# A four-layer sequence model with routed experts: the first layer's tiles run between the first two groups, groups are formed in sorted order, and v is made in three products

## The chip, the cores and the metric

The kernel runs on one core of one Trainium2 chip. The metric is device time in microseconds (us) of one execution; lower is better. The core's engines are named as in the profile: PE (TensorE, matrix products and transposes), PEld (its weight loads, beside the products), DVE (VectorE), ACT (ScalarE), POOL (GpSimd) and SP (SyncE, which here only issues transfers). Each engine works through its own list of instructions in order, and semaphores order the engines among each other. Every engine's list is written out by hand.

## The reference, cut to what matters

There are 64 sequences of 64 tokens with 256 features. Four layers follow one another:

```
# layer 0, one of three branches per sequence (condition 0, 1 or 2)
out_nr  = gelu(x @ w1_nr  + b1_nr)  @ w2_nr  + b2_nr
out_tsr = gelu(x @ w1_tsr + b1_tsr) @ w2_tsr + b2_tsr
out_sr  = gelu(gelu(x @ w1_sr + b1_sr) @ w2_sr + b2_sr) @ w3_sr + b3_sr
x = layernorm(x + out_of_the_condition) * gamma + beta
# layer 1, an adapter whose 64x64 matrix is chosen per sequence
h = gelu(x @ down_W.T + down_b);  h = h @ expert_W[domain].T + expert_b[domain] + domain_emb[domain]
x = layernorm(h @ up_W.T + up_b + x) * ln_gamma + ln_beta
# layer 2, a transformer block with a bias per sequence and a mask
x = ln(x) * (1 + scale) + shift                     # scale, shift from the sequence's timestep
q, k, v = x @ Wq + bq, x @ Wk + bk, x @ Wv + bv     # 16 heads of 16
x = x + softmax(q @ k / 4 + attention_bias, masked) @ v @ Wo + bo
x = x + gelu2((ln(x) * g2 + beta2) @ W1 + b1) @ W2 + b2
# layer 3, normalisation over features, then over tokens, a style per sequence, 8 experts
h = style(norm_over_tokens(layernorm(x)));  the two best of 8 experts per token, with softmax gates
y = sum over the two of gate * (relu(h @ exp_w1[e] + exp_b1[e]) @ exp_w2[e] + exp_b2[e]);  out = x + y
```

The result is float32. Products that need more than the fast fp32r format gives are made as three products of high and low parts: high by high, high by low, low by high.

## The kernel before, in words

**First layer.** The 64 sequences are sorted by their condition, each class is filled up to a multiple of four, and 18 tiles (NR) of four sequences, 256 tokens, are worked through. A tile's round on PE is: the products with w1 (`r_up`), the transposes of the next tile's x (`r_xT`) and of the tile before (`r_turn`), the products with w2 (`r_mid`), and for the tile before those with w3 (`r_down`). ACT makes the GELUs, DVE the high parts (a cast to fp32r), POOL the low parts of the hidden rows (`rh_l`, a subtraction), on which `r_mid` waits by the semaphore `rh_split`. POOL also builds x plus the second bias row of the class (`r_x`). The weights of a tile's class are copied from `w1cat`, which holds high and low parts, into `w1now`. The normalised rows go to a DRAM tensor `x1n`, to the place of the original sequence. The x tiles have two buffers; SP asks for tile t+2 once tile t is used up. The tables of all later layers are loaded and prepared between tiles 0 to 9 (the `setup` entries).

**Groups.** Then 8 groups (NG) of 8 sequences in their original order, 512 tokens, go through four streams of steps: A (layer 1 and q, k, v), B (attention), D (feed-forward), C (layer 3 up to the ranks of the experts). In round i, A works on group i, B on i-1, D on i-2 and C on i-3, and the list `ORDER` interleaves their steps on every engine. PE's eight result banks are shared out by `FILLS`: four to A and D, four to B and C. Group 0's A steps run alone, after the first layer's last tile; round 1 has A and B, round 2 A, B and D. SP loads a group's x from `x1n`, its attention bias (eight transfers of 256 KB), and stores the block's result `xres` to the DRAM tensor `sums`.

**The drain and the experts.** The last steps of D and C stand in the list `DRAIN`, together with the loads of the experts' second weights and their splits into high and low parts (`high2` on ACT, `low2` on DVE, in the order `SPLIT`). Each token's two rows are scattered to its experts' rows; then 71 tiles of 128 rows go through their expert, and their rows are added to `sums` by indirect transfers.

Of the kernel before, what the change touches and what calls it, by code (L numbers as in the profile page):

```python
# [33 lines left out]
P = 128  # L34
# [32 lines left out]
         ("C.hr", NG - 2), ("C.ge", NG - 2), ("D.n4", NG - 1), ("C.rk", NG - 2), ("C.h4", NG - 1), ("C.tok", NG - 1),  # L67
         ("C.scat", NG - 2), ("C.hf", NG - 1), ("C.lg", NG - 1), ("C.ge", NG - 1), ("C.hr", NG - 1), ("C.rk", NG - 1),
         ("C.scat", NG - 1)]
SPLIT = [0, 1, 2, 3, 6, 4, 5, 7]  # L70
# [33 lines left out]
RN = RT // P  # L104

class Units:
# [4 lines left out]
    def __init__(self, units, banks, filled, read_by, end=NG):  # L111
        self.units, self.banks, self.filled_sem, self.read_by = units, banks, filled, read_by
        self.end = end
        self.at = {u[0]: k for k, u in enumerate(units)}

# [20 lines left out]
    def wait_free(self, pe, i, name):  # L136

        k, last = self.at[name], {}
# [58 lines left out]
def build(nc, t):  # L197

    ctx = ExitStack()
    with ctx:  # L200
# [16 lines left out]
        x1n = dram("x1n")  # L217

# [20 lines left out]
        brow = mspace[:, 0:3 * D].rearrange("p (c n) -> p c n", n=P)  # L239
        browt = mspace[:, 3 * D:4 * D]  # L240
# [5 lines left out]
        ctile = sb("ctile", [P, 3, 3])  # L246
        cpos = sb("cpos", [B, 4])
        seqs = sb("seqs", [1, 2, NSLOT], I32)
        tcls = sb("tcls", [1, 3, NR], I32)
        b1t = sb("b1t", [P, 2, 4])  # L250
        mcolt = sb("mcolt", [P, RN])
# [4 lines left out]
        bsel1 = sb("bsel1", [A1, B])  # L256
        widx = sb("widx", [1, B], I32)
# [3 lines left out]
        tok = sb("tok", [P, TT])  # L261
# [52 lines left out]
        with ExitStack() as first_part:  # L314
            rsb = lambda name, n, dt=F32: sb(name, [P, n * 512], dt, first_part)
            r_ins, r_high, r_outs, r_w1, r_raw, r_w1_low, route = (
                rsb("r_ins", 7), rsb("r_high", 4, F32R), rsb("r_outs", 3), rsb("r_w1", 10, F32R), rsb("r_raw", 5),
                rsb("r_w1_low", 2, F32R), rsb("r_route", 1))
        mslot = route[:, 0:3 * NSLOT].rearrange("p (k s) -> p k s", k=3)
        mval, mlin = (route[:, 216 + k * NSLOT:216 + (k + 1) * NSLOT].rearrange("p (n j) -> p n j", j=2) for k in range(2))  # L320
        mcol = route[:, 360:360 + 2 * RN * NR].rearrange("p (k n) -> p k n", k=2)
        cslot = route[0:B, 440:440 + NSLOT // 2].bitcast(BF16)

        rx_in = cut(0, 1024, [2, RN, D], r_ins)
        ru = cut(2, 512, [RN, D], r_ins)
        rx_b = cut(3, 1024, [2, RN, D], r_ins)
        rh_f = cut(5, 1024, [4, RT], r_ins)
        rh_h, rh_l = (cut(k, 1024, [4, RT], r_high) for k in (0, 2))
        rg_f = cut(0, 512, [DC, RT], r_outs)
        ry = cut(1, 1024, [2, RN, D], r_outs)  # L330
        w1cat = [cut(k, 2048, [2, 8, P], r_w1) for k in (0, 4)]
        w1now = [cut(8, 1024, [2, 4, P], r_w1), cut(0, 1024, [2, 4, P], r_w1_low)]
        w2raw0 = cut(0, 2560, [10, D], r_raw)
        early = gsb("early", [P, NE * FC * D])

        whigh, wlow = (gsb(n, [P, 12 * D], F32R) for n in ("whigh", "wlow"))
        both = lambda a, n: [w[:, a * D:a * D + 2 * n].rearrange("p (k n) -> p k n", k=2) for w in (whigh, wlow)]
        wq, wk, wf1 = both(0, D), both(2, D), both(4, FF)
# [5 lines left out]
        wv, wo = (wat[:, k * 512:(k + 1) * 512].rearrange("p (k n) -> p k n", k=2) for k in range(2))  # L344
        wff = gsb("wff", [P, 8 * D])
# [4 lines left out]
        with ExitStack() as first_part:  # L350
            w2hi, w2lo = (sb(n, [P, 12, D], F32R, first_part) for n in ("w2hi", "w2lo"))
# [1891 lines left out]
```

## Time and profile before

| | us |
|---|---|
| median of 3 runs | 1498.71 (1495.31 to 1500.89) |
| the profiled execution's own time | 1501.2 |
| its span, first to last instruction | 1499.2 |
| PE busy | 1244.4 (83%) |
| DVE busy | 848.1 (57%) |
| ACT busy | 625.9 (42%) |
| POOL busy | 544.6 (36%) |

The rows further down come from that one profiled execution. Its span is 2.0 us shorter than its time, and the time is 2.5 us above the median of the runs. Busy times of PE are those of pipelined products, whose records overlap. The clock is the mean granted clock of PE in a stretch as a share of 2.4 GHz; it has two levels, 1.2 and 2.4 GHz. A row of the timeline gives the start, the length, and in brackets the idle time before it with what ended it.

### The profile page before, as it was taken

How to read it: one execution, taken by the hardware profiler on the slowest of the kernel's cores; microseconds unless marked ns; L12 is line 12 of the kernel's file. 1: busy time of each engine (PE TensorE's matmuls, PEld its weight loads, DVE VectorE, ACT ScalarE, POOL GpSimd, SP SyncE). 2: the span in 40 equal slices, each digit the busy share in tenths (PEclk: the TensorE clock that was granted, in tenths of full speed). 3: DMA queues.
4: the chain of work that ended last, by engine and by line, in shares of the span. 5: the costliest groups of instructions: out<-in, count | busy, mean ns of one | idle time of the engine just before them, and what ended most of it. 6: DMA issues, size and time to landing. Idle time of an engine off the chain costs nothing.

```text
span 1499.2 us, 33339 instructions
## 1 busy us (share of the span) xinstructions
PE 1244.4 (83%) x9974; PEld 1048.7 (70%) x9975; DVE 848.1 (57%) x2150; ACT 625.9 (42%) x1338; POOL 544.6 (36%) x636
## 2 busy tenths in 40 slices
PE   3598783385989898989899897539999999999993
PEld 3587773153657575756565665339999999999993
DVE  6577774335456858585848574644445444444451
ACT  3355551132747373737364545413333333333331
POOL 4478682213132242434334223332323333233232
PEclk9799996578999999999999998759999999999997
DMA  7311115022223232323204108166666666666664
GB/s 167 92 45 50 42 47 82 27 42 29 43 30 57 29 86 29 85 28 69 43 29 69 43 1 267 59 161 210 183 205 199 187 208 191 194 207 185 203 202 131
DMA packets 152217, 159.57 MB, mean 106 GB/s; under 512 B 81248, under 2 KB 130904, under 8 KB 151960
## 3 DMA queue, kind: packets, MB, share of 16 engines
q1 hardware_dynamic: 132584, 132.56, 32.4%
q0 software_dynamic: 13616, 17.78, 5.8%
q10 hardware_dynamic: 5952, 8.40, 2.0%
q8 instruction: 36, 0.59, 0.2%
q14 instruction: 29, 0.24, 0.1%
HBM read 130.97 MB, written 31.92 MB: 109 GB/s over the span
## 4 chain that ended last, share of the span: by engine, by line
PE 61%; DVE 12%; issue 4%; POOL 3%; ACT 3%; DMA 1%; SPq 1%; POOLq 0%; DVEq 0%; ACTq 0%
PE banks_b L1101 13%; PE banks_a L671 11%; PE banks_a L1088 9%; PE banks_b L1088 8%; PE banks_a L847 4%; PE banks_a L754 3%; PE banks_b L671 2%; PE banks_b L792 2%; PE banks_b L779 1%; PE banks_b L863 1%; DVE more L1590 1%; ACT early L1135 1%; PE banks_a L1076 1%; PE banks_b L771 1%; DVE sc L1519 1%
## 5 line engine op out<-in xcount | busy, mean ns | idle before, releaser
L1101 PE MATMUL banks_b<-w2high,hid_h 128*128 x568 | 166.5, 293 | 0.0
L1101 PE MATMUL banks_b<-w2high,hid_l 128*128 x568 | 160.7, 283 | 0.0
L1101 PE MATMUL banks_b<-w2low,hid_h 128*128 x568 | 160.6, 283 | 0.0
L1135 ACT ACTIVATE hid<-banks_a,b1c 128x128 f32<-128x128 f32 x288 | 82.2, 368 | 181.6 <-PE banks_a L1088 181.6
L1135 ACT ACTIVATE hid<-banks_b,b1c 128x128 f32<-128x128 f32 x280 | 79.9, 369 | 150.1 <-PE banks_b L1088 150.1
L2205 POOL DMA_INDIRECT sums<-ys,idxc x71 | 118.8, 1673 | 55.9 <-POOL idxc L2202 51.2
L1088 PE MATMUL banks_a<-xsT,w1slot 128*128 128x128 f32 x1152 | 136.4, 278 | 0.0
L1088 PEld LDWEIGHTS banks_a<-xsT,w1slot 128*128 128x128 f32 x1152 | 133.8, 195 | 0.0
L1088 PE MATMUL banks_b<-xsT,w1slot 128*128 128x128 f32 x1120 | 130.8, 275 | 0.0
L1088 PEld LDWEIGHTS banks_b<-xsT,w1slot 128*128 128x128 f32 x1120 | 128.2, 192 | 0.0
L847 PE MATMUL banks_a<-late,wff 128*128 128x512 f32 x256 | 123.7, 642 | 1.5 <-ACT early L1135 1.5
L2202 POOL CAST idxc<-sc 128x1 uint32 (+1 forms) x71 | 14.5, 205 | 268.3 <-DMA sums<-ys,idxc 246.1
L2003 DVE COPY xsT<-banks_a 128x256 f32<-128x256 f32 x71 | 30.1, 424 | 143.5 <-PE banks_a L1076 143.5
L1101 PEld LDWEIGHTS banks_b<-w2low,hid_h 128*128 128x128 f32 x568 | 108.6, 191 | 0.0
L1101 PEld LDWEIGHTS banks_b<-w2high,hid_h 128*128 128x128 f32 x568 | 108.5, 191 | 0.0
L1101 PEld LDWEIGHTS banks_b<-w2high,hid_l 128*128 128x128 f32 x568 | 108.5, 191 | 0.0
L2102 POOL TENSOR_TENSOR sc<-sc,smx 128x1024 f32<-128x1024 f32 x32 | 60.2, 1901 | 131.8 <-DVE smx L1525 131.8
L847 PEld LDWEIGHTS banks_a<-late,wff 128*128 128x128 f32 x256 | 52.0, 208 | 63.4 <-issue 60.8
L2017 DVE TENSOR_TENSOR hid_l<-hid,hid_h 128x512 fp32r<-128x512 f32 x142 | 91.4, 684 | 0.0
L2027 DVE TENSOR_TENSOR ys<-banks_b,b2rows 128x256 f32<-128x256 f32 x71 | 30.1, 425 | 82.4 <-PE banks_b L1101 42.5
L1135 ACT ACTIVATE late<-banks_a,colv 128x512 f32<-128x512 f32 x80 | 54.2, 706 | 52.2 <-PE banks_a L671 50.6
L1558 DVE TENSOR_TENSOR dlow<-late,dhigh 128x512 fp32r<-128x512 f32 x16 | 11.1, 692 | 111.7 <-ACT dhigh L1135 111.7
(383 smaller groups left out, 3033.7 us busy)
## 6 DMA issues: line engine op xcount, KB each, us to landing
w1slot<-L_cond_exp_w SPq DMA_DIRECT2D x71, 1024.0 KB, 5.0
early<-fside_Bx16xSxS SPq DMA_DIRECT2D x64, 256.0 KB, 5.4
xs<-rows_in SPq DMA_DIRECT2D x71, 129.0 KB, 4.4
w2raw<-L_cond_exp_w SPq DMA_DIRECT2D x8, 1024.0 KB, 13.2
r_ins<-x SPq DMA_DIRECT2D x72, 64.0 KB, 2.1
early<-x1n SPq DMA_DIRECT2D x8, 512.0 KB, 4.0
sums<-xres SPq DMA_DIRECT2D x8, 512.0 KB, 5.9
x1n<-xmT ACTq DMA_DIRECT2D x36, 64.0 KB, 2.0
```

Source lines behind the costliest of these rows:

```text
L671: last = mm(o, a, b, start=(k == 0), stop=(k == len(pairs) - 1))
L754: last = mm(o, xmT[:, k, b * S:(b + 2) * S], wv[:, k, :], start=(k == 0), stop=(k == 1))
L792: last = nc.tensor.transpose(ub.bank(f"pt{duo}{k}")[:, m * P:(m + 1) * P], sc[:, n // 8, 2 * (n % 8):2 * (n % 8) + 2, :].rearrange("p a b ...
L847: last = mm(ua.bank(f"g{c}"), wf2[:, k, ck(c)], fT[:, k, :], start=(k == 0), stop=(k == FC - 1))
L1088: last = mm(bank8(2 + 2 * k + h)[:, ck(f % 4)], w1slot[k][:, c, ck(f)], xsT[:, k, ck(c)], start=(c == 0), stop=(c == 1))
L1101: last = mm(bank8(6 + k)[:, 0:D], h[:, k, f, :], w[:, bass.ds(e * FC + f, 1), :].rearrange("p a n -> p (a n)"), start=(f + n == 0), stop=( ...
L1135: return nc.scalar.activation(out, src, func, **kw)
L2003: cp(xsT[:, k, :], bank8(k)[:, 0:D]).then_inc(sem("xsT_copied"), 1)
L2017: tt(hid_l[:, k, at, :], hid[:, k, at, :], hid_h[:, k, at, :].bitcast(F32), ALU.subtract)\
L2027: after(tt(ys[:, k, :], bank8(6 + k)[:, 0:D], b2rows[:, bass.ds(e, 1), :].rearrange("p a n -> p (a n)"), ALU.add), "y_biased", t_ + 1)
L2102: g.tensor_tensor(sc[:, pr, :, :], sc[:, pr, :, :], wide, ALU.subtract)\
L2205: g.indirect_dma_start(out=sums, out_offset=bass.IndirectOffsetOnAxis(ap=idxc[:, k:k + 1], axis=0), in_=ys[:, k, :], in_offset=None, compu ...
```

## The change

**Interleaved start.** The first layer's rounds are no longer a loop followed by group 0. A list `RAMP` writes out the order, on every engine, of the tiles' parts (a: `r_up`; b: `r_turn` of the tile before and `r_xT` of the next; c: `r_mid`; d: `r_down` of the tile before), of the table preparations (S) and of the steps of A for groups 0 and 1 and of B for group 0. Tiles 0 to 5 stand alone, `A.x1` of group 0 comes before tile 6, and round 2 follows behind the list. A function `ramp_banks` works out which result bank each part uses and who had it before.

**Groups in sorted order.** A group is now eight neighbours in the sorted order of the sequences, so that group 0 needs only the first tiles. The permutation is computed in `setup_perm`, and with it the per-sequence indices; the mask is gathered by POOL into a DRAM tensor and loaded from there; biases and `sums` are addressed through `permi`, so that a group's store is eight transfers of 64 KB in place of one of 512 KB.

**First layer's operands.** The x tiles have five buffers and are updated in place. The second bias row enters as a product of ones with a table of three bf16 parts (`b2tab`, built by POOL in `setup_b2`), at the start of parts c and d, in place of POOL's `r_x`. The raw w1 is kept, and `r_w` makes the high part on ACT and the low part on DVE for each tile. The feed-forward's first weights take the raw w1's place in SBUF, are loaded behind tile 16's stores and split at S18; its second weights are loaded after the last tile.

**v** is made by three fp32r products of high and low parts for seven of the eight pairs of sequences. **The drain** has another order of steps and of splits, and the experts' second biases are loaded behind the first two tiles' rows.

The diff, cut to its core:

```diff
 DRAIN = [...,
-         ("C.hr", NG - 2), ("C.ge", NG - 2), ("D.n4", NG - 1), ("C.rk", NG - 2), ("C.h4", NG - 1), ("C.tok", NG - 1),
-         ("C.scat", NG - 2), ("C.hf", NG - 1), ...]
-SPLIT = [0, 1, 2, 3, 6, 4, 5, 7]
+         ("D.n4", NG - 1), ("C.hr", NG - 2), ("C.rk", NG - 2), ("C.h4", NG - 1), ("C.tok", NG - 1), ("C.ge", NG - 2),
+         ("C.scat", NG - 2), ("C.hf", NG - 1), ...]
+SPLIT = [0, 1, 2, 3, 4, 6, 7, 5]
...
+RAMP = ["X0 S20", "a0 b0 c0 d0 S0", "a1 b1 c1 d1 S1", "a2 b2 c2 d2 S2", "a3 b3 c3 d3 S3", "a4 b4 c4 d4 S4",
+        "a5 b5 c5 d5 S5",
+        "A.x1:0 a6 A.dn:0 b6 c6 A.ex:0 d6 S6 A.up:0 a7 b7 A.r1:0 c7 d7 S7 A.n1:0 a8 b8 c8 A.s2:0 d8 S8 A.n2:0",
+        "a9 b9 A.x2:0 c9 d9 S9 A.q:0 a10 A.k:0 b10 A.v0:0 c10 A.v1:0 d10 S10",
+        "B.s0:0 a11 A.x1:1 b11 c11 B.e0:0 A.dn:1 B.m0:0 d11 B.t0:0 A.ex:1 a12 b12 B.s1:0 A.up:1 c12 d12 B.p0:0 A.r1:1",
+        "a13 B.e1:0 b13 A.n1:1 B.m1:0 c13 B.t1:0 d13 a14 A.s2:1 b14 c14 B.p1:0 A.n2:1 d14 a15 B.o:0 b15 c15 A.x2:1 d15",
+        "a16 A.q:1 b16 c16 A.k:1 d16 a17 b17 A.v0:1 c17 d17 a18 b18 A.v1:1 c18 d18 a19 S18 c19 B.r2:0 B.n3:0"]
...
# SP
+            sp.wait_ge(sem("mask_gathered"), 16)
+            sp.dma_start(maskp, mgat).then_inc(sem("mask_moved"), 16)
+            for t_ in range(NR):
+                if t_ == 4:
+                    wait_stored((3,))
+                    sp.dma_start(xin, x1n_v[:, 0:TT, :]).then_inc(sem("x_loaded"), 16)
+                if t_ > 0 and t_ + 4 < NR:
+                    load_x(t_ + 4)
+                store_n(t_)
...
+                if t_ == 16:
+                    sp.wait_ge(sem("rw_low"), NR)
+                    sp.dma_start(raw(0, FF), kview("L2_cond_W1")).then_inc(sem("wf1_loaded"), 16)
+            sp.wait_ge(sem("ry_ready"), NR)
+            sp.dma_start(wf2, kview("L2_cond_W2")).then_inc(sem("wf2_loaded"), 16)
+            wait_stored(range(NR - 3, NR))
...
             def store_x(i):
                 sp.wait_ge(sem("xres_ready"), i + 1)
-                sp.dma_start(sums_v[:, part(i, TT), :], xres[:, :, :]).then_inc(sem("x_stored"), 16)
+                for b in range(GB):
+                    q = sp.value_load(permi[0:1, part(i, GB, b, 1)], min_val=0, max_val=B - 1)
+                    sp.dma_start(sums[bass.ds(q * S, S), :], xres[(b % 2) * S:(b % 2 + 1) * S, b // 2, :])\
+                        .then_inc(sem("x_stored"), 16)
...
# PE
+                parts = [(x[:, k, :], w[:, k, :]) for x, w in ((thigh, wvs[0]), (thigh, wvs[1]), (tlow, wvs[0])) for k in range(2)]
...
-                            if b + 1 < GB:
-                                last = mm(o, xmT[:, k, b * S:(b + 2) * S], wv[:, k, :], start=(k == 0), stop=(k == 1))
+                        if b + 1 < GB:
+                            for k, (x, w) in enumerate(parts):
+                                last = mm(o, x[:, b * S:(b + 2) * S], w, start=(k == 0), stop=(k == len(parts) - 1))
...
+            def r_c(t_):
...
+                if t_ == 0:
+                    pe.wait_ge(sem("w_split"), 1)
+                    pe.wait_ge(sem("b2tab_ready"), 1)
+                wait_bank("U", t_)
+                mm(bank8(BANK_OF["U", t_]), ones[0:3, :], b2_row(at[0][0]), start=True, stop=False)
...
# DVE
-                cp(w1now[1], w1cat[1][:, :, bass.ds(e, 4), :].bitcast(F32)).then_inc(sem("rw_low"), 1)
+                v.wait_ge(sem("rw_high"), t_ + 1)
+                tt(w1now[1], w1raw[:, :, bass.ds(e, 4), :], w1now[0].bitcast(F32), ALU.subtract).then_inc(sem("rw_low"), 1)
...
# POOL: r_x is gone; before tile 0's bias column and low parts stands
+            def setup_b2():
...
+                follow(g.tensor_copy(blimb[0], braw))
+                follow(g.tensor_tensor(bleft, braw, blimb[0], ALU.subtract))
+                for out, at in parts:
+                    last = g.tensor_scalar(out, blimb[0][:, at], ident[0:3, 0:1], None, ALU.mult)
+                follow(last)
+                for m in (1, 2):
+                    follow(g.tensor_copy(blimb[0], bleft))
+                    follow(g.tensor_tensor(bleft, bleft, blimb[0], ALU.subtract))
+                    follow(g.tensor_scalar(blimb[1], blimb[0], ident[0:3, m:m + 1], None, ALU.mult))
+                    for out, at in parts:
+                        last = g.tensor_tensor(out, out, blimb[1][:, at], ALU.add)
```

## Rows read from the trace of the kernel before

**Rows 1.** Stages: length; busy PE, PEld, DVE, ACT, POOL; PEclk, DMA share, GB/s.

```profile
48.30:242.00 193.70, 158.50 (x1197) 151.75 (x1198) 144.50 (x306) 98.89 (x199) 131.04 (x140) 0.93 0.16 43
242.00:265.00 23.00, 1.66 (x9) 1.60 (x9) 5.16 (x11) 1.09 (x2) 3.29 (x9) 0.50 0.85 134
265.00:384.20 119.20, 73.38 (x537) 51.22 (x537) 45.64 (x102) 33.66 (x58) 26.36 (x32) 0.74 0.16 27
0.00:386.10 386.10, 249.19 (x1841) 218.06 (x1842) 220.91 (x503) 148.62 (x284) 183.59 (x223) 0.85 0.27 61
```

**Rows 2.** The same view of one steady group round.

```profile
527.88:606.91 79.03, 72.14 (x572) 49.10 (x570) 54.26 (x144) 42.39 (x69) 29.28 (x30) 0.96 0.27 55
```

**Rows 3.** Waits of PE from 48 to 242 us: total us, times, longest.

```profile
PE banks_a L1005 <- POOL r_high L2146: 31.2, 16, 4.4
```

**Rows 4.** Timeline of PE in the first layer: start, length, operation.

```profile
48.33 1.12 PE L966 MATMUL banks_a<-ident,r_ins 128*128 128x128 f32 x4 [11.79 <-DMA r_ins<-x]
...
56.34 0.50 PE L979 MATMUL banks_a<-thigh,r_w 128*128 128x256 f32 x2
...
98.55 0.38 PE L1005 MATMUL banks_a<-w2hi,r_high 128*128 x1 [0.56 <-POOL r_high L2146]
...
103.26 0.32 PE L941 MATMUL banks_b<-late,sc 32*64 32x64 f32 x2
103.52 0.51 PE L979 MATMUL banks_a<-thigh,r_w 128*128 128x256 f32 x2
...
106.49 0.60 PE L966 MATMUL banks_a<-ident,r_ins 128*128 128x128 f32 x4
...
108.45 0.38 PE L1005 MATMUL banks_a<-w2hi,r_high 128*128 x1 [0.93 <-POOL r_high L2146]
```

**Rows 5.** Timeline of PE in rounds 2 and 3: mask products, then v.

```profile
406.87 1.02 PE L771 MATMUL banks_b<-mspace,identb 128*128 128x512 bf16 x4
...
449.35 6.21 PE L754 MATMUL banks_a<-wat,xmT 128*128 128x256 f32 x28
455.48 1.09 PE L758 MATMUL banks_a<-wat,xmT 128*64 128x256 f32 x8
```

**Rows 6.** Groups of POOL, 0 to 36 us: busy us, mean ns.

```profile
L2136 POOL TENSOR_SCALAR r_ins<-mspace,mcolt 128x256 f32<-128x256 f32 x4 | 3.9, 985 | 0.2
...
L2140 POOL TENSOR_TENSOR r_ins<-r_ins 128x512 f32<-128x512 f32 x2 | 2.5, 1274 | 0.2
```

**Rows 7.** Groups of DVE, 99 to 235 us.

```profile
L1836 DVE CAST r_w_low<-r_w 128x1024 fp32r x12 | 9.3, 773 | 0.0
...
L1907 DVE TENSOR_TENSOR wlow<-hrow,whigh 128x2048 fp32r<-128x2048 f32 x1 | 2.3, 2273 | 0.0
```

**Rows 8.** Groups of ACT, 99 to 235 us.

```profile
L1135 ACT ACT_TABLE_LOAD x5 | 6.4, 1283 | 2.6 <-PE banks_a L979 2.5
```

**Rows 9.** Timeline of SP's transfers: issue start, length.

```profile
164.51 4.63 SPq L521 DMA_DIRECT2D r_ins<-x  x4
```

**Rows 10.** Transfers by line: count, KB each, median us from issue to landing.

```profile
early<-x1n SPq DMA_DIRECT2D x8, 512.0 KB, 4.0
...
x1n<-xmT SPq DMA_DIRECT2D x36, 64.0 KB, 2.0
...
hrow<-L_cond_W ACTq DMA_DIRECT2D x1, 1024.0 KB, 5.1
wff<-L_cond_W SPq DMA_DIRECT2D x1, 1024.0 KB, 9.1
```

**Rows 11.** Timeline of POOL in the drain.

```profile
922.88 2.94 POOL L2108 TENSOR_TENSOR t_rstd<-t_var,mhalf 128x16 f32<-128x16 f32 x1
...
962.26 4.88 POOL L2108 TENSOR_TENSOR t_rstd<-t_var,mhalf 128x16 f32<-128x16 f32 x1 [10.71 <-DVE t_var L1581]
```

**Rows 12.** Timeline of PE in the drain, group 7's way to the feed-forward.

```profile
908.30 1.06 PE L687 MATMUL banks_b<-ident,more 128*128 128x128 f32 x8 [1.87 <-ACT hrow L1135]
...
914.46 1.97 PE L696 MATMUL banks_a<-ident,more 128*128 128x128 f32 x8 [4.76 <-ACT more L1135]
```

More of the change, by code:

```diff
@@ L136, in wait_free @@
     def wait_free(self, pe, i, name):
+        if isinstance(i, int) and (i, name) in self.before:
+            for semaphore, value in self.before[i, name]():
+                pe.wait_ge(semaphore, value)
+            return
         k, last = self.at[name], {}
@@ L400, in build @@
         raw = lambda a, n: hspace[:, a * D:a * D + 2 * n].rearrange("p (k n) -> p k n", k=2)
-        raw_qk = [xres[:, 2 * k:2 * k + 2, :] for k in range(2)]
         vec = sc[:, 0, 0:2, :].rearrange("p a b -> p (a b)")
@@ L1051, in _ @@
-            for c in range(DC):
-                for k in range(2):
-                    last = mm(PS[:, c:c + 1], wo[:, k, ck(c)], col("L2_cond_bv", k), start=(k == 0), stop=(k == 1))
-            last.then_inc(sem("setup_filled"), 1)
-            pe.wait_ge(sem("ry_ready"), NR)
-            for s in ORDER:
-                if s[0] == "A" and s in steps:
-                    steps[s](0)
+            ramp(steps, {"X": r_xT, "a": r_a, "b": r_b, "c": r_c, "d": r_d,
+                         "S": lambda n: setup[n]() if n in setup else None})
@@ L1059, in _ @@
             pe.wait_ge(sem("setup_read"), 9)
-            pe.wait_ge(sem("l3_loaded"), 16)
-            rounds(steps, 1, "AB")
             rounds(steps, 2, "ABD")
@@ new lines, in r_x, with r_a @@
+                v.wait_ge(sem("rx_high"), t_ + 1)
+                tt(rx_l, tiles(PX(t_)), rx_h.bitcast(F32), ALU.subtract).then_inc(sem("rx_split"), 1)
+            def r_a(t_):
+                if 1 <= t_ <= NR:
+                    v.wait_ge(sem("ru_copied"), 2 * t_)
+                    row = rx[:, (t_ - 1) % NBUF, :, :]
+                    for n in range(RN):
+                        last = stt(row[:, n, :], ru[:, n, :], mcol[:, part(t_ - 1, RN, n, 1)], row[:, n, :], ALU.mult, ALU.add)
+                    last.then_inc(sem("r_mixed"), 1)
+                if t_ >= 2:
+                    v.wait_ge(sem("r_rstd"), t_ - 1)
+                    stt(rnb[:, :], rmv[:, :, 0], -1.0, rrs[:, :], ALU.mult, ALU.mult).then_inc(sem("rnb_ready"), 1)
+                if t_ < NR:
+                    for p in range(2):
+                        at = slice(2 * p, 2 * p + 2)
+                        v.wait_ge(sem("rh_ready"), 2 * t_ + (p + 1))
+                        cp(rh_h[:, at, :], rh_f[:, at, :]).then_inc(sem("rh_high"), 1)
@@ L1944, in _ @@
-            rounds(steps, 1, "AB")
+            ramp(steps, {"X": lambda t_: r_x(t_) or setup_w2(), "a": r_a, "b": r_b, "c": r_c, "d": r_d,
+                         "S": lambda n: [f() for f in setup.get(n, ())]})
             rounds(steps, 2, "ABD")
```

899 lines of the change are left out of this document (463 added, 436 removed).

## Prediction

> **What bounds the kernel now.** I read the page first (its slices split the span in three), then the busy times by stage, TensorE's waits and timeline, and last the other queues of the stages that the diff touches.
>
> The span has three parts: a start, up to 386.1 us, where the second layer's feed-forward of group 0 (`D.h3`) begins; six group rounds and their drain, to about 1000 us; the expert tiles after it. The expert tiles are TensorE's own (the page's slices show it busy nearly throughout), and the diff leaves them alone. A steady group round takes 79.0 us with TensorE busy for 72.1, 91% [rows 2]. The start is the loose part: of its 386.1 us TensorE is busy for 249.2, at a granted clock of 0.85 [rows 1]. The reader is to see three holes in it. In the first layer's 18 tiles TensorE works 158.5 of 193.7 us [rows 1]; 31.2 us of the rest is one wait, for GpSimd's low part of the hidden rows, 16 times [rows 3], and 11.8 us more goes in one wait for the third tile's x [rows 4]. Then TensorE does almost nothing for 23 us (1.7 us busy), while the first layer's last rows are stored and loaded again, and then it is busy 73.4 of 119.2 us at a clock of 0.74, since groups 0 and 1 have nothing beside them [rows 1]. So the start is bound by chains between engines, and work from another chain put into the holes is worth time until an engine is full.
>
> **The change, part by part.** I build the new start in four pieces and compare its end with 386.1.
>
> *Up to tile 6.* Tiles 0 to 5 still run without a group beside them. Removed: the x wait of 11.8 us, since five buffers let the third tile's x be asked for before the large tables. Added: a table of second-layer biases in three bf16 parts on GpSimd (`setup_b2`), ahead of the first tile's `b1t` and low parts. It handles 2304 elements per partition in scalar products, 3840 in sums and 2304 in copies; at 985 ns per 256 and 1274 ns per 512 (the copies taken at the sums' rate) that is 8.9 + 9.6 + 5.7 = 24 us [rows 6]. These operations have 3 partitions and partly bf16 where the rows have 128 and fp32, so this is an estimate, 18 to 26. It starts when the bias rows land, near 15 us, and ends near 38; ScalarE's first GELU waits for it, behind that the whole of tile 0. Tile 0's middle products, then at about 40 instead of 29, put tile 2's start near 56, where it is now (56.3 [rows 4]): the gain is paid back. Vector's longer slot and permutation setup (some 25 small operations) lies under that wait and costs nothing; without it, it would be about 5 us. From 56.3 to tile 6 at 103.5 [rows 4] the chain stays, GELU, cast, low part, so the wait mostly stays too. GpSimd is freed of 12 scalar products and as many sums and copies in every 12 tiles, which helps a little, and each tile gains two bf16 products of 512 columns, priced by the four of 0.24 us that start at 406.87 [rows 5]: 0.5 us. Tile 6 at 102, ends 95 and 110.
>
> *The wait for group 0's x.* Before `A.x1` of group 0, tile 3 must be normalised, stored and read back. The normalisation comes in the middle of round 5, when TensorE has some 4 us of that round left; then two stores at 1.16 us each to issue [rows 9], 2.0 us to land and 4.0 us for the load [rows 10] make 8.3, with the load's own issue about 9. Plus 5, ends 0 and 10. The 23 us hole is gone.
>
> *Twelve tiles with two A passes and one B pass between them.* TensorE's work: middle and down products 98.55 to 103.26, up 103.52 to 106.49, transposes 1.0, which is 8.7 us a tile [rows 4], with the bias products 9.2, times 12 = 110. A twice and B once are the 73.4 busy us of rows 1; times their clock of 0.74 that is 54 us at full clock (without overlap of records, by single steps, I get 57). Sum 165. Vector is nearly as full: 144.5 us in the 193.7 of the tiles, 7.6 per tile, so 91 for twelve, plus 45.6 for the passes [rows 1], plus 0.4 per tile because the low part of the weights is now a subtraction of 1024 columns (half of 2.27 us) in place of a copy of 0.77 [rows 7]: 141. Engines work in order, so neither fills up: the tiles alone reach 82% (158.5 of 193.7 [rows 1]), the steady rounds 91% [rows 2]. I take 85%, nearer to the tiles, since twelve tiles of the same chain are in it: 165/0.85 = 194; ends 181 (91%) and 221 (75%). ScalarE gets exps among GELUs, which each need a table load of 1.28 us [rows 8]: four more loads, 5.1 us, off the path while ScalarE has half its time free. The Trainium skill ("ScalarE: Activation LUTs", Table sets: the hidden batching unit) wants activations batched by set and gives about 2.7 us per load with its drain, which speaks against this interleave: four loads would be 11 us by it, 5.1 by the trace, and nothing in the sum unless they fall on the path.
>
> *The end of the start.* The feed-forward's first weights now load only after tile 16's stores (SyncE's step 16), as they take the place of the first layer's raw weights. After that normalisation come two stores (2.3 us [rows 9]), the load of 1 MB (5.1 to 9.1 [rows 10]), ScalarE's high part (some 2), Vector's low part (2.27 [rows 7]). `setup_f1` stands before `B.r2` on Vector and before `B.n3` on ScalarE, so group 0's statistics and normalisation wait behind it, then take some 5.3 us more (from 908.30 and 0.9 to 914.46 in the drain [rows 12]), and only then `D.h3` runs. From the last tiles TensorE has 7 us of work left: it waits about 15 to 19 us, I take 17, ends 8 and 25. Group 1's bias load comes after this on SyncE; the chunks of `D.f1` cover it, and without them it would add some 4 us.
>
> Sum: 102 + 5 + 194 + 17 = 318 against 386.1, minus 68.
>
> *v in three products.* Before, 7.1 us per group (449.35 to 455.48 and 1.02 [rows 5]). Seven of eight sequence pairs now take 6 fp32r products in place of 2 fp32 ones: 42 at the 0.124 us of the 24 products in 106.49 minus 103.52 [rows 4] is 5.2, the last 1.0 stays. That is minus 0.9 per group; for groups 2 to 7 between 0 and minus 6, as waits on `C` steps can take some back: minus 4.
>
> *The drain.* `D.n4` of group 7 moves ahead of group 6's exp with its table load, which shortens the way to `C.h4` by about 1.5 us (1.28 of it in rows 8; the row copies that it also passes must still be done before `C.h4` gets its second bank); one weight split leaves its place beside GpSimd's power, which took 4.88 us there and 2.94 without [rows 11]: minus 1.9. Together minus 3.5, ends 0 and minus 6.
>
> *At nothing:* the eight stores of 64 KB per group for one of 512, at 1.16 us each [rows 9] 9.3 us on SyncE in a round of 79, where the next writer of `xres` comes a round later; the bias loads through `permi` (same count and size); the mask through GpSimd's gather (needed by group 0's scores, long after); the expert biases loaded behind the first rows (needed only by the first output). Without their cover each would cost single microseconds.
>
> Total minus 75.5: the profiled execution's own time is 1501.2, so 1425.7; it lies 2.5 above the median of the runs, so **1423**.
>
> **Rivals.** *Denser overlap*: the fill reaches the steady rounds' 91% and the weights' wait half hides: minus 13 and minus 9 gives about 1400. For it: two full chains instead of one. Against: Vector and TensorE both near full, in order.
> *Hardly any overlap*: twelve tiles at the 9.9 us of now (98.55 to 108.45 [rows 4]) and the passes' 119.2 us [rows 1] one after the other, 238 instead of 194: 1467. Every wait of a group step stands in the queue ahead of a tile's step on GpSimd and Vector; still faster, since the 23 us hole is gone.
> *SyncE's queue becomes the bound (slower)*: x of tile t+4 is asked for only behind the landing of tile t-1's stores, and mask, bias and x of the groups stand in the same queue. Two stores and four loads issue in 7 us [rows 9], with two landings of 2.0 [rows 10] that is 11, and two rounds of 9.9 less 4 us leave 16. If the queue came late by 5.8 us for each of the 13 tiles 5 to 17, the gain is eaten; at 8 us it is 1527. Against it: SyncE is mostly idle in the tiles now.
>
> **How the numbers follow.** Forecast 0.62 (1405 to 1442), denser 0.20, hardly any overlap 0.13, queue 0.05. The range leaves out the outer half of the dense and the outer third of the loose case and the queue: 1385 to 1462. No change means within 0.5%, 7.5 us, about what a measurement of this kernel can tell. Faster 0.94, same 0.02, slower 0.04.
>
> **What the profile after would show.** Right: group steps between the tiles' steps; no hole of 20 us before `A.x1`; `D.h3` near 318 us after a TensorE wait of 10 to 20 us that ends with the new weights' chain; TensorE's wait for the first GELU near 38 us; v near 6.2 us. Wrong: tile 6 starting after 110, a fill well under or over 194 us, or x loads on the path of tiles 5 to 17.

## The result and the profile after

| | before | after |
|---|---|---|
| median | 1498.83 us (4 runs) | 1476.67 us (4 runs, 1473.43 to 1479.34) |
| ratio to before, 95% interval | | 0.9854, 0.9826 to 0.9881 |
| profiled execution: time, span | 1501.2, 1499.2 | 1479.34, 1477.6 |
| PE, DVE, ACT, POOL busy | 1244, 848, 626, 545 | 1253, 868, 622, 489 |

Faster by 22 us, as to the sign, but by less than a third of the 75.5 us forecast, and outside its range. Four marks in both traces show where the gain lies. `D.h3` of group 0 starts at 374.9 us in place of 386.1: 11.2 us. From there to the first product of the last group's feed-forward (919.17 before, 901.61 after) it is 6.4 us less, from that to the first expert tile's transposes (999.84, 978.12) 4.2 less, and the expert tiles take the same, 499.4 and 499.5. So the rounds and the drain gave 3 us more than the 7.5 us forecast, and the start gave 11 in place of 68. (The profiled execution is the slowest of the four; a run below with the same start reached `D.h3` at 367.8.)

The stages of the start in the profile after, in the columns of [rows 1]; the fill, from `A.x1` of group 0 to the last tile, once whole and once in three parts:

```profile
56.00:115.20 59.20, 47.10 (x331) 41.73 (x331) 43.26 (x97) 24.41 (x49) 18.34 (x19) 0.90 0.21 48
115.20:150.00 34.80, 31.76 (x174) 25.49 (x175) 16.24 (x37) 13.78 (x28) 8.28 (x13) 0.78 0.11 28
150.00:289.20 139.20, 100.28 (x797) 86.11 (x795) 94.82 (x168) 59.97 (x111) 50.86 (x46) 0.85 0.20 43
289.20:359.00 69.80, 62.33 (x480) 52.48 (x480) 45.86 (x102) 29.70 (x64) 16.60 (x18) 0.99 0.13 33
115.20:359.00 243.80, 194.36 (x1447) 164.08 (x1447) 156.92 (x306) 103.45 (x203) 75.73 (x76) 0.88 0.16 38
359.00:374.90 15.90, 0.07 (x2) 0.04 (x1) 4.40 (x12) 5.64 (x9) 2.42 (x6) 0.62 0.52 155
```

The reader is to see three different densities in the fill: 91% at a low clock, 72% at 0.85 in the long middle, 89% at full clock at the end; and the 16 us of nothing behind it. The 23 us hole of [rows 1] is gone. TensorE's timeline at the joints of the start: first tile's bias product and middle products, the wait for group 0's x, `D.h3`:

```profile
37.40 0.38 PE L1171 MATMUL banks_a<-early,ones 3*128 x1 [1.30 <-issue]
41.47 0.58 PE L1178 MATMUL banks_a<-w2hi,rh_h 128*128 x1 [3.69 <-POOL rh_l L2236]
63.39 0.38 PE L1178 MATMUL banks_b<-w2hi,rh_h 128*128 x1 [0.44 <-POOL rh_l L2236]
...
115.24 1.97 PE L832 MATMUL banks_a<-ident,early 128*128 128x128 f32 x8 [3.87 <-DMA early<-x1n]
...
374.89 1.94 PE L832 MATMUL banks_a<-ident,more 128*128 128x128 f32 x8 [15.83 <-ACT early L1275]
```

TensorE's longest waits in the fill (total us, times, longest), which answer to the one long row of [rows 3]: it is no longer one wait repeated, but single ones at the joints of group steps and tiles.

```profile
PE banks_b L929 <- ACT ru L1275: 8.7, 1, 8.7
PE banks_a L1178 <- POOL rh_l L2236: 8.0, 3, 6.7
PE banks_a L891 <- DVE rx_l L1975: 6.4, 1, 6.4
PE banks_b L1178 <- POOL rh_l L2236: 6.3, 3, 3.9
PE banks_b L908 <- DVE rx_l L1975: 4.2, 1, 4.2
PE banks_a L832 <- DMA early<-x1n: 3.9, 1, 3.9
```

L929 are the score transposes of `B.t1`, L1178 part c, L891 v, L908 the mask products of `B.s`. Behind the 6.7 us stands this, first Vector's two sums that add the middle product of the tile before to its x (L1982), then GpSimd's `A.n1`:

```profile
155.11 5.04 DVE L1982 SCALAR_TENSOR_TENSOR rx<-ru,early,rx 128x256 f32<-128x256 f32 x2
```

```profile
154.52 2.87 POOL L2194 TENSOR_TENSOR early<-early,g1row 128x1024 f32<-128x1024 f32 x1
157.47 2.40 POOL L2196 TENSOR_TENSOR early<-early,be1row 128x1024 f32<-128x1024 f32 x1
```

A pair that takes 0.9 us elsewhere takes 5.0 while GpSimd runs (called the lock below), and the next tile's high part, and so its low part, stand behind it. v now takes 5.03 us for its 42 products in the chain that ended last, against 6.13 in [rows 5], and then the last pair as before.

### The profile page after: what moved, and what is told of

It is laid out like the page before. It is cut to its first block, busy times and chain, and to the rows that moved or that the text cites. A ratio compares the mean times of both kernels' runs of the same rounds, so it can differ in the third digit from the quotient of the medians.

```text
span 1477.6 us, 34009 instructions
## 1 busy us (share of the span) xinstructions
PE 1253.3 (85%) x10131; PEld 1053.3 (71%) x10132; DVE 868.5 (59%) x2162; ACT 622.4 (42%) x1335; POOL 489.3 (33%) x562
## 4 chain that ended last, share of the span: by engine, by line
PE 66%; DVE 15%; ACT 6%; POOL 4%; issue 4%; DMA 3%; SPq 1%; ACTq 1%; POOLq 0%; DVEq 0%
PE banks_b L1241 14%; PE banks_a L1228 9%; PE banks_a L807 9%; PE banks_b L1228 8%; PE banks_a L986 4%; PE banks_a L891 3%; PE banks_a L1178 2%; PE banks_b L807 2%; PE banks_b L929 2%; PE banks_b L1146 2%; PE banks_b L916 1%; DVE more L1704 1%; PE banks_b L1002 1%; DVE sc L1633 1%; PE banks_a L1216 1%
## 5 line engine op out<-in xcount | busy, mean ns | idle before, releaser
L2318 POOL DMA_INDIRECT sums<-ys,idxc x71 | 115.8, 1631 | 55.6 <-POOL idxc L2315 50.9
L1275 ACT ACTIVATE late<-banks_a,colv 128x512 f32<-128x512 f32 x80 | 54.1, 706 | 52.5 <-PE banks_a L807 50.4
L2113 DVE CAST hid_h<-hid 128x512 fp32r<-128x512 f32 x142 | 61.2, 431 | 18.4 <-ACT hid L1275 14.9
```

Of the source, the lines that this page charges most:

```text
L1275: return nc.scalar.activation(out, src, func, **kw)
L2113: cp(hid_h[:, k, at, :], hid[:, k, at, :]).then_inc(sem("hid_high"), 1)
L2318: g.indirect_dma_start(out=sums, out_offset=bass.IndirectOffsetOnAxis(ap=idxc[:, k:k + 1], axis=0), in_=ys[:, k, :], in_offset=None, compu ...
```

## The experiments

Theory A, formed on these rows: the fill's long middle is bound by chains between engines, since a group step's work on Vector, ScalarE or GpSimd, or the result bank that it needs, stands between a tile's part a and its part c; where it waits, TensorE pays again by a lower clock. Rivals: Vector, or its lock with GpSimd, is the bound (B); the interleaving itself is worth little; the end has further chains (C).

### No interleaving

```diff
-        "A.x1:0 a6 A.dn:0 b6 c6 A.ex:0 d6 S6 A.up:0 a7 b7 A.r1:0 c7 d7 S7 A.n1:0 a8 b8 c8 ...
+        "a6 b6 c6 d6 S6 a7 b7 c7 d7 S7 a8 b8 c8 ... a18 b18 c18 d18 a19 S18 c19
+        "A.x1:0 A.dn:0 A.ex:0 ... A.v1:0 A.x1:1 A.dn:1 B.s0:0 A.ex:1 B.e0:0 ... A.v0:1 A.v1:1"]
```

SyncE's loads of the groups' x move behind the tiles with them.

> All tiles first, then the steps of group 0 alone, then round 1, as in the kernel before; everything else as in the changed kernel. The step of the prediction that is tried: the interleaving makes 194 us out of 238. If interleaving really saves that much (the prediction), this kernel is some 44 us slower than the changed one, near 1520. If it saves next to nothing, because the tiles' waits and the low clock come back inside it (theory A: what the fill took, 244 us, is what tiles and passes take one after the other, 119 + 119, plus bias products), then this kernel lies within 15 us of the changed one, 1465 to 1490, since it also hides the 15.8 us wait for the feed-forward's weights behind the passes.

Ratio 0.9954 (0.9939 to 0.9969), 1492.2 us: 15 slower than the changed kernel, between the two expectations and nearer to theory A's. Two stretches of it, four tiles and the three passes:

```profile
208.00:254.00 46.00, 37.60 (x279) 33.21 (x277) 34.99 (x63) 19.03 (x43) 15.90 (x15) 1.00 0.17 40
266.00:393.00 127.00, 73.26 (x568) 51.46 (x567) 49.05 (x109) 38.21 (x66) 30.69 (x41) 0.72 0.18 44
```

A tile of the new kind by itself takes 11.5 us (46.0/4), not the 9.9 taken from [rows 4] (one round; the twelve from it take 10.95 each in the trace before, 98.55 to 229.96). The passes take 127 in place of 119, and 10.0 of it is a wait that the expectation held hidden here: the split of the feed-forward's weights stands ahead of the evictions of `A.x1` in ScalarE's list.

```profile
276.75 3.64 PE L808 MATMUL banks_a<-early,downT 128*64 128x512 f32 x4 [10.00 <-ACT early L1276]
```

TensorE's timeline of one tile shows its waits: ahead of part d's bias product, for part c's operand, and ahead of the next part d.

```profile
232.24 0.38 PE L1189 MATMUL banks_b<-early,ones 3*128 x1 [1.09 <-ACT ru L1276]
239.22 0.38 PE L1179 MATMUL banks_b<-w2hi,rh_h 128*128 x1 [0.82 <-POOL rh_l L2237]
243.81 0.38 PE L1189 MATMUL banks_b<-early,ones 3*128 x1 [1.09 <-ACT ru L1276]
```

The wait for the low part has become short (0.8 against a mean of 1.95 in [rows 3]), but ahead of part d TensorE now stops for 1.1 us; the row names ScalarE's copy, which ends at the same moment, while what became of the reads of the class numbers (below) speaks for those. No run tried it on these tiles. From tile 6 on this kernel needs 282 us to `D.h3` (about 111 to 393), the changed one 263. So the interleaving does save some 18 us up to there, and about 15 in the end, each kernel with a wait for the same weights in it (10.0 and 15.8).

### Another order of the list

```diff
-... S7 A.n1:0 a8 b8 c8 ... b10 A.v0:0 c10 A.v1:0 d10 S10  B.s0:0 a11 A.x1:1 ...
-... a12 b12 B.s1:0 A.up:1 c12 d12 ...  a13 B.e1:0 b13 A.n1:1 B.m1:0 c13 B.t1:0 d13
+... S7 a8 A.n1:0 b8 c8 ... b10 c10 A.v0:0 d10 A.v1:0 S10  a11 B.s0:0 A.x1:1 ...
+... a12 b12 c12 B.s1:0 A.up:1 d12 ...  a13 B.e1:0 b13 c13 A.n1:1 B.m1:0 d13 B.t1:0
```

> Same work, only the order in the list: A.n1 of both groups behind the next tile's part a, v and the second scores of group 0 behind part c, the first scores behind part a, part c of tile 13 ahead of A.n1 and B.m1. Theory A (TensorE's waits sit at five places, where a group step's work on Vector, ScalarE or GpSimd, or the bank it needs, stands between a tile's parts; each wait of over 3 us costs again by the clock): the five waits of 6.7, 6.4, 8.7, 4.2 and 3.9 us shrink to some 10 us together, the clock of the fill rises from 0.88 to about 0.93, and the fill shrinks by 15 to 35 us: 1442 to 1462. Rival B (Vector, held up by GpSimd's wide operations, is full, wherever they stand): the waits move to other places, change under 8 us: 1469 to 1480.

Ratio 0.9785 (0.9755 to 0.9816): 10 us less than the changed kernel, 1467. The fill, and its longest waits:

```profile
113.90:347.20 233.30, 195.28 (x1447) 165.01 (x1447) 148.68 (x306) 103.55 (x203) 73.94 (x76) 0.89 0.17 40
```

```profile
PE banks_b L934 <- DVE rx L2017: 6.8, 2, 3.6
PE banks_a L812 <- ACT rh_f L1280: 4.0, 1, 4.0
PE banks_a L837 <- DMA early<-x1n: 3.8, 1, 3.8
```

The same 1447 products are as busy and at the same clock, but the rest of the fill shrinks from 49.4 us (243.8 less 194.4) to 38.0. The five places were causes, and order alone moves them. The gain lies between the two expectations: below the 15 us that theory A wanted, above the 8 of rival B, and the clock did not rise, which theory A had said too.

How much of it is a shorter chain and how much a shorter lock is not separated. The new order also puts the pair of sums ahead of `A.n1`: Vector is busy for 148.7 us of the fill in place of 156.9, and 5.4 of the 8.2 are these sums, before and after the reordering:

```profile
L1982 DVE SCALAR_TENSOR_TENSOR rx<-ru,early,rx 128x256 f32<-128x256 f32 x24 | 17.0, 748 | 0.0
L1987 DVE SCALAR_TENSOR_TENSOR rx<-ru,early,rx 128x256 f32<-128x256 f32 x24 | 11.6, 523 | 0.0
```

### The wide operations on Vector

```diff
 # DVE, in the list's steps of groups 0 and 1 (A.n1) and group 0 (B.s0, B.s1); POOL leaves them out
+                tt(x2row, nrow, wide(g1row), ALU.mult).then_inc(sem("x2_ready"), 1)
+                v.wait_ge(sem("x2_ready"), 2 * i + 1)
+                tt(x2row, x2row, wide(be1row), ALU.add).then_inc(sem("x2_ready"), 1)
...
+                    tt(sc[:, pr, :, :], sc[:, pr, :, :], wide, ALU.subtract).then_inc(sem("centered"), 1)
```

> The four sums and products of A.n1 for groups 0 and 1 and the four subtractions of group 0's scores run on Vector in place of GpSimd, at the same places of the list. 17.6 us leave GpSimd, about 10 us come to Vector. Theory A with a lock (Vector's operations with two operands in SBUF stand still while GpSimd runs a wide one: 5.0 us for a pair that takes 0.9): the pairs at 155 and 226 us go back to 0.9, the waits of TensorE that follow them, 6.7 and 3.9 us, fall to 2 or less, and the time falls by 4 to 10 us: 1467 to 1473. Without a lock (the long times of those pairs have another cause): Vector has 10 us more to do and the time stays or rises by up to 8 us.

Ratio 0.9869 (0.9843 to 0.9894): the changed kernel's within the intervals. The lock is there and goes; the time does not. The same pair on Vector, and what TensorE waits for at two of the places:

```profile
157.99 0.88 DVE L1997 SCALAR_TENSOR_TENSOR rx<-ru,early,rx 128x256 f32<-128x256 f32 x2
```

```profile
161.22 0.58 PE L1178 MATMUL banks_a<-w2hi,rh_h 128*128 x1 [5.24 <-POOL rh_l L2252]
...
288.48 2.82 PE L929 MATMUL banks_b<-ident,sc 128*128 128x128 f32 x12 [12.98 <-ACT ru L1275]
```

The pair is back to 0.9 us, but Vector does 2.4 us of `A.n1` ahead of it at the same place, so 5.2 of the 6.7 us stay; and at `B.t1` Vector now does the 2.4 us of the other group's `A.n1` ahead of the sums of `B.m1`, so that the transposes start 2.1 us later (288.48 for 286.38) and TensorE, which comes to them earlier, waits 13.0 us in place of 8.7. At these two places it is the place in the list that costs, not which of the two engines works there. Vector as the bound is not excluded by this run: with the lock gone and the moved work added it is busy for about as long as before, 153.4 us against 156.9 in the same stretch.

```profile
115.20:359.00 243.80, 190.82 (x1435) 161.18 (x1435) 153.41 (x310) 103.46 (x203) 57.05 (x67) 0.88 0.17 37
```

### The end of the fill: one edit, then three

```diff
-... a19 S18 c19 B.r2:0 B.n3:0
+... a19 c19 B.r2:0 B.n3:0 S18
```

> The split of the feed-forward's first weights (S18) stands behind B.r2 and B.n3 of group 0 in every list, so that group 0's statistics and normalisation no longer wait behind it. If the wait of 15.8 us before D.h3 is this order (as the prediction said), D.h3 comes about 8 to 9 us earlier, near 366, and the time falls to about 1468; if the weights themselves bind, because the next product D.f1a waits for them anyway (they are split near 369), D.h3 comes earlier but the time falls by under 4 us.

Ratio 0.9837 (0.9817 to 0.9857), 2 us or nothing. `D.h3` starts at 364.3 after a wait of 8.8 us, as expected: 10.6 us earlier, of which 7.1 are the shorter wait, the rest an execution that was quicker up to there. Of these 7.1 most are gone by the next round (73.8 us from `A.dn` to `A.dn` became 79.5). Vector waits here:

```profile
374.39 2.36 DVE L1638 TENSOR_TENSOR sc<-banks_b,early 128x1024 f32<-128x1024 f32 x2 [5.48 <-DMA early<-fside_Bx16xSxS]
```

This is group 1's attention bias, which SyncE asks for only behind the last tile's stores: the load that the prediction saw and held covered. So together with the second order of the list:

```diff
-... c17 d17 a18 b18 A.v1:1 c18 d18 a19 S18 c19 B.r2:0 B.n3:0
+... c17 d17 B.r2:0 a18 b18 A.v1:1 c18 d18 a19 B.n3:0 c19 S18
 # SP
+                if t_ == 16:
+                    sp.wait_ge(sem("rw_low"), NR)
+                    sp.dma_start(raw(0, FF), kview("L2_cond_W1")).then_inc(sem("wf1_loaded"), 16)
                 store_n(t_)
-                if t_ == 16:
...
+                if t_ in (14, 15):
+                    sp.wait_ge(sem("scored"), half(0, t_ - 14, 1))
+                    load_bias(1, t_ - 14)
...
```

> The second order of the list (as tried alone, 10 us) together with three edits at the end of the fill: the statistics of group 0 (B.r2) behind tile 17's part d of the tile before and B.n3 ahead of the last store, the split of the feed-forward's weights last, their load ahead of tile 16's stores, and group 1's bias loads behind tiles 14 and 15 in place of after the last tile. Theory A: the 15.9 us wait ahead of D.h3 had three reasons one behind the other (the split ahead of the statistics, the load behind the stores, then group 1's bias loads), so with all three moved it shrinks to under 6 us and round 2 keeps its 73 us: 1452 to 1459. Rival C: yet another chain stands behind them (as the bias loads did when the split alone was moved), and it is 1460 or more.

Ratio 0.9710 (0.9690 to 0.9730), 1457.5 us, 10 us below the second order alone and within theory A's range, but its wait ahead of `D.h3` is 8.6 us, not under 6:

```profile
350.67 1.94 PE L840 MATMUL banks_a<-ident,more 128*128 128x128 f32 x8 [8.61 <-ACT early L1283]
```

Against the second order alone `D.h3` comes 12.4 us earlier (363.08 there): 7.3 by the shorter wait (15.9 there) and 5 by the fill (228.1 us, to 342.1), and round 2 keeps its length (72.9 from `A.dn` to `A.dn`). What is left of the wait is ScalarE's: its last normalisation, the issue of two stores and the high part of the feed-forward's weights stand ahead of the evictions of `A.x1`. This version beats both kernels.

```profile
346.05 1.69 ACTq L1497 DMA_DIRECT2D x1n<-rx  x2
347.79 1.91 ACT L1283 ACTIVATE wf_high<-hrow 128x2048 fp32r<-128x2048 f32 x1 [2.44 <-issue]
349.74 1.45 ACT L1283 ACTIVATE early<-banks_a,colv 128x512 f32<-128x512 f32 x2
```

A further step put ScalarE's wait for the last stores behind those evictions, and read part d's class numbers ahead of part c:

```diff
 def r_c(t_):   # PE
+    if 1 <= t_ <= NR:
+        down_of[t_] = (cls(t_ - 1, 3), cls(t_ - 1, 4)), cls(t_ - 1, 5)
...
 # ACT
-            rounds(steps, 2, "ABD")
+            rounds(steps, 2, "ABD", {"A.x1": stored})
...
```

> The second order of the list with the three edits at the end (1457), and two more: the three class numbers of part d are read ahead of part c's waits, and ScalarE's wait for the last stores stands behind A.x1 of group 2 in place of ahead of it. If the reads cost TensorE about 1 us in a third of the tiles and the stores' wait 2 to 3 us ahead of D.h3: 1448 to 1454. If other waits take their place, within 3 us of 1457.

Ratio 0.9727 (0.9707 to 0.9747): no gain. The wait ahead of `D.h3` is 7.6 us in place of 8.6, with the same row ahead of the evictions (stores at 353.88, high part at 355.62, evictions at 357.44) and the same 2.44 us between normalisation and high part: the wait for the last stores to land was not what held them. The reads cost where they now stand, ahead of part c's bias product (L1183):

```profile
PE banks_b L1183 <- issue: 12.4, 6, 2.9
PE banks_a L1183 <- issue: 6.3, 4, 3.2
```

### Terms by themselves: v, the drain, the bias table and its products

```diff
-for k, (x, w) in enumerate(parts): last = mm(o, x[:, b * S:(b + 2) * S], w, ...)
+for k in range(2): last = mm(o, xmT[:, k, b * S:(b + 2) * S], wv[:, k, :], ...)
```

> The changed kernel with v made as before, from fp32 operands in two products for every pair. The prediction: 0.9 us more for each of the eight groups, of which the six in rounds 2 to 7 are certain to show, so 4 to 7 us more than the changed kernel (1481 to 1484 if that runs at 1477). Rival: the rounds are set by waits elsewhere and hide it, under 2 us.

Ratio 0.9921 (0.9902 to 0.9941), 10 us slower than the changed kernel. From the first feed-forward product of group 0 to that of the last group, after and with v undone:

```profile
382.60:901.60 519.00, 465.89 (x3849) 320.57 (x3848) 348.72 (x907) 276.73 (x443) 182.03 (x177) 0.95 0.25 57
```

```profile
383.90:912.50 528.60, 474.84 (x3769) 325.53 (x3765) 349.04 (x907) 277.09 (x443) 182.09 (x177) 0.95 0.24 56
```

Before, the stretch took 527.5 us. So all of the rounds' gain is v's, 9.6 us and not 4. TensorE's busy time falls by 9.0; 1.1 a group by the products themselves (6.13 to 5.03 and one pair unchanged) makes 6.6 of it, the rest goes unexplained.

```diff
 DRAIN = [...,
-         ("D.n4", NG - 1), ("C.hr", NG - 2), ("C.rk", NG - 2), ("C.h4", NG - 1), ("C.tok", NG - 1), ("C.ge", NG - 2),
+         ("C.hr", NG - 2), ("C.ge", NG - 2), ("D.n4", NG - 1), ("C.rk", NG - 2), ("C.h4", NG - 1), ("C.tok", NG - 1),
          ...]
```

> The changed kernel with the drain's steps in the order of before (C.hr and C.ge of group 6 ahead of D.n4 of group 7); the order of the weight splits stays the new one. The prediction gave 1.5 us to the step order and 1.9 to the splits: this kernel is 1 to 3 us slower than the changed one, and group 7's way from its feed-forward to its first expert rows is that much longer in the trace. Rival: the order of steps gives nothing, and the 4.1 us that the drain became shorter come from the splits alone.

Ratio 0.9851 (0.9822 to 0.9881): the times can't tell it from the changed kernel, whose interval is as wide as the term. The traces can: from the transposes of `D.r3` of group 7 to the first expert tile it takes 51.3 us (919.33 to 970.62), after 48.4 (929.71 to 978.12), before 52.5. So the order gives 2.9 and the splits, by what is left, 1.2, where 1.5 and 1.9 were forecast; each is one execution.

```diff
 def setup_b2():   # POOL
-    follow(g.tensor_copy(blimb[0], braw))
-    follow(g.tensor_tensor(bleft, braw, blimb[0], ALU.subtract))
...
+    last = g.memset(b2tab[:, :, :], 0.0)
```

> The table of the first layer's second bias rows is filled with zeros by one operation instead of the fourteen of setup_b2, so those biases are left out of the result; the bias products stay. The prediction: the table delays the first GELU by as much as the removed wait for x gave (about 10 us); so the first GELU comes 5 to 10 us earlier, A.x1 of group 0 near 107, and the time falls by 5 to 8 us, to 1469 to 1472. Rival: Vector's longer slot and permutation setup, or x itself, binds right behind it, and less than 3 us come back.

Ratio 0.9782 (0.9762 to 0.9802), 1469.9 us, 7 less than the changed kernel by the medians and 11 by the ratios; in the trace the first GELU comes at 33.1 in place of 38.7 and `A.x1` at 108.75 in place of 115.24. The table costs 6.5 us at `A.x1`, 5 to 7 against the runs with the same start, which have it between 113.9 and 115.5. The first GELU comes 5.6 earlier, at the low end of the 5 to 10 expected, since TensorE's first up products, for which ScalarE now waits, end only at 31.8:

```profile
31.81 1.28 ACT L1275 ACT_TABLE_LOAD   x1 [14.48 <-PE banks_b L1146]
```

```diff
 def r_c(t_): ...
-    mm(bank8(BANK_OF["U", t_]), ones[0:3, :], b2_row(at[0][0]), start=True, stop=False)
 def r_d(t_): ...
-    mm(PZ(t_ - 1), ones[0:3, :], b2_row(b3), start=True, stop=False)
...
```

> The kernel without the second bias table (as tried alone, 1470) and also without the bias products of parts c and d, and without the reads of their class number; the second biases are left out of the result. The prediction priced the products at 0.5 us a tile, 9 us for 18 tiles. The profile has two of 0.38 us a tile, each with a gap of some 0.3 us behind it, and 1 us for reading the class ahead of some of the second ones: if that all lies on the path, it is 1.3 to 2 us a tile and this kernel takes 1438 to 1450; at the predicted price 1458 to 1463; if other waits hide it, over 1465.

Ratio 0.9724 (0.9699 to 0.9750), 8.7 us below the last one (give or take some 5, by the two intervals), 0.48 us a tile: the price forecast, although a tile by itself shows more (above). That the rest is taken back by waits fits the trace, where part c's longest grows from 6.7 to 7.1 and that of `B.t1` from 8.7 to 10.1, but was not tried by itself.

### What the clock costs

The changed kernel and the one with the old drain have the same list up to the end of the fill, but the profiled executions took 243.8 and 237.8 us for it. The second one's first 34.8 us and its whole fill, to be held against the rows of the first above:

```profile
114.00:148.80 34.80, 31.44 (x217) 26.09 (x217) 21.67 (x48) 17.95 (x38) 11.81 (x17) 0.96 0.14 35
114.00:351.80 237.80, 189.59 (x1447) 160.71 (x1447) 157.35 (x306) 103.53 (x203) 76.44 (x76) 0.89 0.17 39
```

At 0.96 TensorE gets through 217 products in place of 174, and the fill is 6.0 us shorter. That is the whole price of the clock in this stretch (31.8 us busy at 0.78 would be 25.8 at 0.96): TensorE is busy for nine tenths of it. To try it where it waits, products whose result is overwritten were put into two waits.

```diff
 def r_c(t_): ...
+    for _ in range({8: 20, 11: 12}.get(t_, 0)):
+        mm(bank8(BANK_OF["U", t_]), ones[0:3, :], b2_row(at[0][0]), start=True, stop=True)
```

> The changed kernel with 20 more bias products, whose result the next one overwrites, ahead of tile 8's part c, and 12 ahead of tile 11's: TensorE works in the two waits for GpSimd's low part (6.7 and 3.9 us) that it would otherwise sit out. 0.24 us each at full clock, they fit. Theory A (a wait of some us is paid a second time by the clock, which is at 0.76 to 0.82 and 0.72 in the stretches around these two): the waits' lengths don't change, the clock of the stretches behind them rises to about 1.0, part c takes 3.1 us in place of 5.5, and the time falls by 3 to 7 us, near 1472. Rival: the clock is low there for another reason, or what is won at TensorE is waited for again at the next chain: within 2 us of the changed kernel.

```diff
 def r_c(t_): ...
+    for k in range({8: 40, 11: 22}.get(t_, 0)):
+        mm(PU(t_, k % 2), w2hi[:, k % 8, 0:P], w2hi[:, 10 - k % 3, :], start=True, stop=True)
```

> As the run with more bias products in the waits of tiles 8 and 11, but the products put into them have the size of part c's own (128 rows by 128 columns by 256, 40 and 22 of them, 0.12 us each at full clock), since the bias products use 3 of TensorE's 128 rows and the clock behind them was as low as before (0.80 from 149 to 184 us). Theory A (a wait costs again by the clock, and real work in it would save that): part c of tiles 8 and 11 runs at full clock, 3.1 us in place of 5.5, and the clock from 149 to 184 us rises above 0.9. Rival: the clock falls in these stretches whether TensorE waits or works, part c still takes 5.5 us, and the time is that of the changed kernel within 3 us.

Ratios 0.9811 (0.9789 to 0.9834) and 0.9852 (0.9834 to 0.9869). The first's interval touches the changed kernel's, and its profile has the better clock already ahead of tile 8, so nothing follows from its time. The stretch from tile 8's part c on: in the run with the old drain, which has no such products, then with the bias products, then with the full-size ones:

```profile
148.80:183.60 34.80, 26.73 (x162) 23.66 (x163) 30.39 (x60) 11.07 (x22) 15.32 (x11) 0.80 0.16 39
```

```profile
148.90:183.70 34.80, 32.59 (x182) 25.62 (x181) 30.35 (x61) 11.04 (x22) 15.23 (x11) 0.80 0.16 41
```

```profile
148.70:183.50 34.80, 28.68 (x206) 25.49 (x205) 31.58 (x63) 12.31 (x24) 15.79 (x11) 1.00 0.16 41
```

With the full-size ones tile 8's part c ran at full clock (0.12 us a product), and the time did not change: Vector, the lock included, is busy for 30 to 32 of these 34.8 us in all three. From `A.x1` to `D.h3` this run takes 254.9 us, the one with the old drain 253.8, and the wait at `B.t1` has grown from 8.7 to 10.6. So around tile 8 the low clock goes with the waits and does not set the end, and that part of theory A falls there. At tile 11 it stays open: its 22 products ran, and after a rest of 2.0 us part c began at half clock all the same (0.21 us a product).

```profile
222.89 0.58 PE L1180 MATMUL banks_b<-w2hi,rh_h 128*128 x1 [2.02 <-POOL rh_l L2238]
```

## Why the prediction was right or wrong

The four pieces of the start were to end at 318 us and ended at 374.9; piece by piece:

- *Up to tile 6*: 102 forecast, 111.4 measured (115.24 less the wait). The estimate of the table (first GELU near 38) and of tile 2's start held, 63.4 for its middle products against 61.1 before; the rounds of tiles 2 to 5 were then each 1 to 2 us longer than those that the prediction kept. 9.4 us, a term mis-sized beyond its own end of 110.
- *The wait for group 0's x*: 5 forecast, 3.9 measured.
- *The fill*: 194 forecast, 243.8 measured (237.8 in another execution of the same list). **This is the step that failed**, at "I take 85%". The work was nearly right: busy time times clock in the three parts is 24.8 + 85.2 + 61.7 = 172 us of full clock against 165, and at 85% that would be 202. The share was wrong, because one share was laid over the whole: by it the three parts would take 29, 100 and 73 us, and they took 34.8, 139.2 and 69.8. So of the 50 us missed, 8 are more work, 6 the clock of the first part, minus 3 the last part, and 39 the middle, where the rest of A and most of B of group 0 and the first half of A of group 1 stand between tiles 8 and 13: 72% busy at 0.85. Reordering five places took 10 us of it, so the order of the list is shown for that much, by shorter chains and a shorter lock together. How the other 29 divide between Vector, whose work the prediction put at 141 us for the whole fill and which was busy for 156.9, and further places stays open. Taking the lock away at the same place, or raising the clock around tile 8, gained nothing by itself.
- *The end of the start*: 17 forecast, 15.8 measured, by the chain named (weights, split, statistics). Behind it stood group 1's bias load, which the prediction priced at 4 us and held covered.
- *v*: minus 4 forecast, minus 8.5 to 10 measured: a term mis-sized. *The drain*: minus 3.5 forecast, minus 4.2 measured.
- *At nothing*: the transfers by sequence and the expert biases cost nothing that shows; the expert tiles took the same time. SyncE's queue did not hold back the x of any tile.
- *The rivals*: the outcome is near that of "hardly any overlap" (238 us of fill, 1467) and 10 us above it, by a mechanism half its own: overlap does save 18 us, but the new tile by itself takes 11.5 us, and its steps and a group's wait for each other in the engines' lists, as that rival said. That its fill fits within 6 us is in part luck, since its 9.9 us a tile was too short.

The table loads stayed at 1.28 us each (seven in the fill, 9.0 us), but they were not all off the path. ScalarE's timeline ahead of the 8.7 us wait:

```profile
270.77 1.28 ACT L1275 ACT_TABLE_LOAD   x1
272.06 2.01 ACT L1275 ACTIVATE sc<-sc 128x1024 f32<-128x1024 f32 x2
274.09 1.28 ACT L1275 ACT_TABLE_LOAD   x1
275.39 0.84 ACT L1275 ACTIVATE rg_f<-banks_a,colv 128x256 f32<-128x256 f32 x2
```

Two loads stand around the exponentials of `B.e1`, and the tile's next GELU, for which Vector then waits ahead of `B.m1`, comes behind both: 2.6 us, read from the rows and not tried. The Trainium skill's rule that the prediction quoted ("ScalarE: Activation LUTs", Table sets: the hidden batching unit), to batch by table set, is borne out in kind there; its 2.7 us a load is not: the exponentials start at 272.06, right where the load of 1.28 us ends.

## What to carry to other kernels

When two chains are laid into each other on engines that work in order, one mean share for the whole misleads: here the stretches came out at 91, 72 and 89% busy, and nearly the whole miss lay in the middle one. List for each joint what stands between a producer and its consumer on every engine, and which bank it takes. Putting a group step's vector work behind the tile's critical hand-over, and its matrix work into the gap, was worth 10 us here. Moving one cause at the end of a stage shows the next: look ahead for what each queue still has to ask for.

## What the hardware showed that was not expected

GpSimd's wide product and sum of `A.n1` held up Vector's two-operand operations for their whole length: 5.04 us for the pair at 155 us, which ended 0.3 us after GpSimd's second operation did, and 0.88 without it. The Trainium skill ("SBUF — State Buffer", SBUF: two separate sides) says that the two share a port pair that one of them holds exclusively for a whole instruction; the trace agrees.

The granted clock of the same stretch of the same list differed between executions, 0.78 and 0.96, after the same wait of 3.9 us for group 0's x. And TensorE at work doesn't by itself hold the clock: with small products (3 rows) in tile 8's wait the stretch behind stood at 0.80, as without any, with full-size ones at 1.00, in one profile each; behind tile 11's shorter row of full-size ones it began at half clock.
